# A four-layer sequence kernel on one core: experts in steps of 512 tokens, with state space work issued between them

**Profiler page.** One profiled execution on the slowest core, in us unless ns is written; L12 is line 12 of the kernel. 1 busy time (PEld: TensorE's weight loads), 2 busy tenths in 40 slices (PEclk: granted clock), 3 DMA queues, 4 the chain that ended last, 5 costly groups with the idle time before them and its releaser, 6 DMA issues.

```text
span 1850.8 us, 27533 instructions
## 1 busy us (share of the span) xinstructions
PE 1692.7 (91%) x9088; PEld 1423.2 (77%) x9088; DVE 1063.4 (57%) x2619; ACT 816.2 (44%) x1841; POOL 680.4 (37%) x553
## 2 busy tenths in 40 slices
PE   7999999999999799999899986788478999999996
PEld 6989999989898578887688874566366888778885
DVE  5777777777777743334533358988966333353334
ACT  5555555555555343334333335544233343334342
POOL 1000000100010055555555532787623555545552
PEclk9999999999999799999999996889679999999999
DMA  4000000000100043333233311111301343433331
GB/s 137 1 24 24 0 23 0 23 23 0 52 0 1 24 143 115 103 119 99 84 114 104 118 33 60 61 53 61 83 9 62 99 119 106 112 104 119 108 111 54
DMA packets 43018, 124.10 MB, mean 67 GB/s; under 512 B 6225, under 2 KB 10321, under 8 KB 41810
## 3 DMA queue, kind: packets, MB, share of 16 engines
q1 hardware_dynamic: 42962, 123.40, 21.9%
HBM read 120.79 MB, written 2.59 MB: 67 GB/s over the span
## 4 chain that ended last, share of the span: by engine, by line
PE 72%; DVE 11%; issue 6%; ACT 5%; POOL 4%; DMA 1%; DVEq 0%; POOLq 0%; SPq 0%; ACTq 0%
PE psum L254 69%; PE psum L1633 2%; POOL mix L903 2%; POOL mix_lo L891 1%; DVE x L217 1%; DVE stats L198 1%; ACT p_sb L1385 1%; DVE mix L1035 1%; POOL l_gated_comb L572 1%; ACT v_hi L1367 1%; DVE l_act_sb L631 1%; DVE v_lo L1466 1%; DVE s_sb L1478 1%; ACT l_act_hi L589 1%; DVE x L652 0%
## 5 line engine op out<-in xcount | busy, mean ns | idle before, releaser
L572 POOL TENSOR_TENSOR l_gated_comb<-l_gated,l_comb 128x512 f32<-128x512 f32 x204 | 265.3, 1300 | 468.1 <-ACT l_gated L585 468.1
L631 DVE TENSOR_TENSOR l_act_sb<-psum,l_gated_comb 128x512 f32<-128x512 f32 x204 | 141.0, 691 | 398.2 <-POOL l_gated_comb L572 398.1
L254 PE MATMUL psum<-xT_hi,l_fw_hi 128*128 128x512 f32 x816 | 325.2, 399 | 1.7 <-DVE l_choice L467 1.7
L254 PE MATMUL psum<-xT_lo,l_fw_hi 128*128 128x512 f32 x816 | 323.9, 397 | 0.0
L254 PE MATMUL psum<-xT_hi,l_fw_lo 128*128 128x512 f32 x816 | 323.6, 397 | 0.0
L589 ACT ACTIVATE l_act_hi<-l_act_sb 128x512 fp32r<-128x512 f32 x204 | 128.9, 632 | 396.3 <-DVE l_act_sb L631 396.3
L633 DVE TENSOR_TENSOR l_act_lo<-l_act_sb,l_act_hi 128x512 fp32r<-128x512 f32 x204 | 143.9, 705 | 151.1 <-ACT l_act_hi L589 151.1
L557 POOL TENSOR_TENSOR l_fw_lo<-l_fw_raw,l_fw_hi 128x512 fp32r<-128x512 f32 x204 | 208.3, 1021 | 50.8 <-ACT l_fw_hi L551 50.8
L1330 POOL TENSOR_TENSOR aw_lo<-aw_raw,aw_hi 128x512 fp32r<-128x512 f32 x32 | 41.1, 1287 | 505.5 <-ACT aw_hi L1361 505.5
L585 ACT ACTIVATE l_gated<-psum 128x512 f32<-128x512 f32 x204 | 121.9, 597 | 152.1 <-PE psum L254 152.0
L254 PEld LDWEIGHTS psum<-xT_hi,l_fw_hi 128*128 128x128 f32 x816 | 155.6, 191 | 36.6 <-issue 1.8
(11 more groups left out here) (219 smaller groups left out, 4019.5 us busy)
## 6 DMA issues: line engine op xcount, KB each, us to landing
l_fw_raw<-l_w SPq DMA_DIRECT2D x102, 384.0 KB, 4.3
l_comb<-l_comb_dram SPq DMA_DIRECT2D x72, 256.0 KB, 3.9
l_comb<-l_comb_dram SPq DMA_DIRECT2D x40, 384.0 KB, 3.6
decay_all<-decay_dram SPq DMA_DIRECT2D x32, 384.0 KB, 3.5
aw_raw<-attn_w SPq DMA_DIRECT2D x8, 1024.0 KB, 4.8
l_comb<-l_comb_dram SPq DMA_DIRECT2D x40, 128.0 KB, 3.4
l_comb<-ones_dram SPq DMA_DIRECT2D x16, 256.0 KB, 4.4
l_comb<-l_comb_dram SPq DMA_DIRECT2D x8, 448.0 KB, 3.7
```

The source lines that it names most:

```text
L254: last = nc.tensor.matmul(out_ap, w, m, start=start and n == 0, stop=stop and n == len(pairs) - 1, **kw)
L572: pool.tensor_tensor(gated_comb[:, c, :], gated[:, c, :], comb[:, buf, c * BANK:(c + 1) * BANK], ALU.mult).then_inc(f["gated_comb_ready"], 1)
L631: dve.tensor_tensor(act_sb[:, c, :], psum[:, U_BANK + c, :], f["gated_comb"][:, c, :], ALU.mult).then_inc(f["act_ready"], 1)
```

**Timings so far.**

| | us |
|---|---|
| time, median of 3 runs | 1848.22 |
| lowest, highest | 1847.54, 1850.29 |
| span of the profiled execution | 1850.8 |
| PE busy in it | 1692.7 (91%) |
| DVE busy | 1063.4 (57%) |
| ACT busy | 816.2 (44%) |
| POOL busy | 680.4 (37%) |
| HBM read, written | 120.79 MB, 2.59 MB |

**Reference program.**

```
f0  attention, 16 heads of 128, causal softmax over 256, output summed over the heads
f1  g, u = x @ wg[e], x @ wu[e];  sum over e of combine[e] * (silu(g) * u) @ wd[e]  + shared expert
    32 experts of width 96 (top 6, sigmoid), shared width 192
f2  state space mixer: in_proj to gate, h, B, C, dt; causal convolution of 4 taps and silu;
    y = (C B^T * decay) @ (h * dt) + D * h; y * silu(gate), rms norm, out_proj
f3  as f1: 16 experts of width 176 (4 groups, best 2, then top 4, softmax), shared width 352
```

**Modification.**

- **Order.** Both expert layers become one sequence of 204 steps, a hidden tile for a quad (512 tokens, two sequences) each, quad after quad. The layer norms, the gating and the whole mixer are cut into pieces placed at fixed steps, beside steps of other quads: pair p of the mixer begins at step 33, 65, 97 or 129, and each head's products stand two steps apart.
- **Weights.** The hi and lo halves are made once, in attention groups 0 to 6, 8 items of 128x768 in each (51 are expert tiles, 4 are in_proj). They are stored to DRAM, and each step loads them: 786,432 bytes (4 KB a partition for gate and up, 2 KB for down).
- **Down projection.** The activations are now the stationary operand and 256 weight columns move: 12 matmuls of 256 columns in place of 6 of 512. The result is token-major; the turn back (64 transposes at the end of each half) is gone.
- **Combine weights.** They multiply after `silu(g) * u` rather than before the product with u, not at all for the shared tiles. Expert rows are ordered so that one broadcast block serves 3 (first layer) or 11 (second) tiles.
- **Buffers.** Gate and up have one PSUM bank each, not two.

```diff
+STEPS = QUADS * (L0["tiles"] + L1["tiles"])
+LAG = 2
...
+FRONT = 33, 65, 97, 129
+NORM0 = None, 1, 10, 19
+NORM1 = 28, 54, 82, 115
...
+        w_split = dram("w_split", [ITEMS, P, 3 * 2 * PART])
...
-        def experts_tensor(f, hooks, second_norm, transposed):
...
-            def down(n, c, buf, first, last_tile):
-
-                s = n * CHUNKS + c
-                if c == 0:
-                    pe.wait_ge(f["d_split"], n + 1)
-                for lows in range(2):
-                    pe.wait_ge((f["act_lo_ready"] if lows else f["act_hi_ready"]), s + 1)
-                    for d in range(DC):
-                        w = slice(WD + d * P, WD + (d + 1) * P)
-                        pairs = passes(fw_hi[:, buf, w], fw_lo[:, buf, w], act_hi[:, c, :], act_lo[:, c, :])
-                        pairs = (pairs[0], pairs[2]) if not lows else pairs[1:2]
-                        last = chain(psum[:, Y_BANK + d * CHUNKS + c, :], pairs, start=first and lows == 0, stop=last_tile and lows == 1,
-                                     skip_group_check=True)
-                last.then_inc(f["down_done"], 1)
...
-        def ssm_schedule():
...
+                    n = SPLITS * g + k
+                    split_store(n, k)
+                    if not isinstance(g, int) or n + 2 < ITEMS:
+                        raw_load(n + 2, k)
+                    if k == 1:
...
+            def gu_load(s):
+                if s >= GU_RING:
+                    sp.wait_ge(u_ready, s - GU_RING + 1)
+                sp.dma_start(gu_w[:, s % GU_RING].rearrange("p j s w -> p j (s w)").bitcast(F32), parts(item(s), 0, 2)).then_inc(gu_loaded[s % GU_RING], 16)
...
+            def comb_load(k):
+                f, q, m, _, _ = COMBS[k]
+                n = f["rows"]
+                if k >= 2:
+                    sp.wait_ge(comb_done, combed(COMBS[k - 2][4]))
+                sp.wait_ge(comb_stored, 16 * (QUADS * f["layer"] + q + 1))
+                for e in range(P // n):
+                    src = comb_dram[f["layer"]][m * (P // n) + e, q * BANK:(q + 1) * BANK]
+                    sp.dma_start(comb[e * n:(e + 1) * n, k % 2, :], src.partition_broadcast(n)).then_inc(comb_loaded[k % 2], 16)
...
+            def split_low(g, k):
+                pool.wait_ge(split_hi, SPLITS * g + k + 1)
+                pool.tensor_tensor(split_stage[:, k % 2, :, 1, :], raw_stage[:, k % 2, :].rearrange("p (j w) -> p j w", j=3),
+                                   split_stage[:, k % 2, :, 0, :].bitcast(F32), ALU.subtract).then_inc(split_lo, 1)
...
+            def combine(s):
+                pool.wait_ge(t_ready, s + 1)
+                pool.wait_ge(comb_loaded[comb_block(s) % 2], comb_landed(comb_block(s)))
+                pool.tensor_tensor(act_sb[:, s % 2, :], act_sb[:, s % 2, :], comb[:, comb_block(s) % 2, :], ALU.mult).then_inc(comb_done, 1)
...
+            def split_high(g, k):
+                act.wait_ge(raw_loaded[k % 2], 16 * ((SPLITS // 2) * g + k // 2 + 1))
+                wait(act, split_stored[k % 2], 16 * ((SPLITS // 2) * g + k // 2))
+                act.activation(split_stage[:, k % 2, :, 0, :], raw_stage[:, k % 2, :].rearrange("p (j w) -> p j w", j=3), ACT.Copy).then_inc(split_hi, 1)
...
+            def gate(s):
+                act.wait_ge(g_ready, s + 1)
+                wait(act, t_ready, s - 1)
+                act.activation(gated[:, s % 2, :], psum[:, G_BANK, :], ACT.Silu).then_inc(gated_ready, 1)
+
+            def high(s):
+                if shared(s):
+                    act.wait_ge(t_ready, s + 1)
+                else:
+                    act.wait_ge(comb_done, combed(s))
+                wait(act, down_done, s - 1)
+                act.activation(act_hi[:, s % 2, :], act_sb[:, s % 2, :], ACT.Copy).then_inc(act_hi_ready, 1)
+
...
+            def activate(s):
+                dve.wait_ge(u_ready, s + 1)
+                dve.wait_ge(gated_ready, s + 1)
+                wait(dve, act_lo_ready, s - 1)
+                dve.tensor_tensor(act_sb[:, s % 2, :], psum[:, U_BANK, :], gated[:, s % 2, :], ALU.mult).then_inc(t_ready, 1)
+
+            def low_half(s):
+                dve.wait_ge(act_hi_ready, s + 1)
+                wait(dve, down_done, s - 1)
+                dve.tensor_tensor(act_lo[:, s % 2, :], act_sb[:, s % 2, :], act_hi[:, s % 2, :].bitcast(F32), ALU.subtract).then_inc(act_lo_ready, 1)
+
+            def add_down(s):
...
+            def gate_up(s):
+                f, q, j = step(s)
+                pe.wait_ge(gu_loaded[s % GU_RING], 16 * (s // GU_RING) + 16)
+                if j == 0:
+                    pe.wait_ge(lnT_lo[2 * f["layer"]], DC * (q + 1))
+                if s == 0:
+                    pe.wait_ge(s_masked, LAST_UNIT)
+                wait(pe, gated_ready, s)
+                for i, bank, ready in ((0, G_BANK, g_ready), (1, U_BANK, u_ready)):
+                    if i:
+                        wait(pe, t_ready, s)
+                    pairs = []
+                    for c in range(DC):
+                        w, t = slice(c * P, (c + 1) * P), slice(q * BANK, (q + 1) * BANK)
+                        pairs += passes(gu_w[:, s % GU_RING, i, 0, w], gu_w[:, s % GU_RING, i, 1, w], xT_hi[:, c, t], xT_lo[:, c, t])
+                    chain(psum[:, bank, :], pairs).then_inc(ready, 1)
+
...
+            def down(s):
+                f, q, j = step(s)
+                last_tile = j == f["tiles"] - 1
+                pe.wait_ge(d_loaded[s % D_RING], 16 * (s // D_RING) + 16)
+                if j == 0:
+                    wait(pe, y_added, 2 * (QUADS * f["layer"] + q))
+                w_hi, w_lo = (d_w[:, s % D_RING, i, :] for i in range(2))
+                pe.wait_ge(act_hi_ready, s + 1)
+                for k in range(QUAD):
+                    t, to = slice(k * P, (k + 1) * P), psum[:, Y_BANK + k // 2, k % 2 * D:(k % 2 + 1) * D]
+                    a = act_hi[:, s % 2, t]
+                    chain(to, ((a, w_hi), (a, w_lo)), start=j == 0 and k % 2 == 0, stop=False, skip_group_check=True)
+                pe.wait_ge(act_lo_ready, s + 1)
+                for k in range(QUAD):
+                    t, to = slice(k * P, (k + 1) * P), psum[:, Y_BANK + k // 2, k % 2 * D:(k % 2 + 1) * D]
+                    last = chain(to, ((act_lo[:, s % 2, t], w_hi),), start=False, stop=last_tile, skip_group_check=True)
+                last.then_inc(down_done, 1)
...
+            def project(p, k):
+                n, part = IN_JOBS * p + k, slice(p * PT, (p + 1) * PT)
+                pe.wait_ge(in_loaded[n % IN_RING], 16 * (n // IN_RING) + 16)
+                pairs = []
+                for c in range(DC):
+                    w = slice(c * P, (c + 1) * P)
+                    pairs += passes(in_w[:, n % IN_RING, 0, w], in_w[:, n % IN_RING, 1, w], xT_hi[:, c, part], xT_lo[:, c, part])
+                chain(psum[:, proj_bank(k), :], pairs).then_inc(proj_ready, 1)
+
...
+            for s in range(STEPS + LAG):
+                if s < STEPS:
+                    gate_up(s)
+                if s >= LAG:
+                    down(s - LAG)
...
+                        gate_turn(L0, q)
+                for p in range(PAIRS):
+                    o = s - FRONT[p]
+                    if o == 0:
+                        if p:
+                            pe.wait_ge(silu_gate_ready, EJ * p)
...
+                    for hd in range(NH):
+                        if o == 15 + 2 * hd:
+                            products(p, hd)
+                    for w in range(EJ):
+                        if o == 16 + 4 * w:
+                            if w < 2:
+                                pe.wait_ge(h_tok_ready, 4 * p + 3 + w)
+                            else:
+                                pe.wait_ge(silu_gate_ready, EJ * p + w - 1)
+                            project(p, JOB_G + w)
+                    if o == 33:
+                        squares(p)
...
```

More of the change, by code:

```diff
@@ L40 @@
 TAKEN = -3e30
[L41 to L45, removed]
+L0 = dict(layer=0, experts=32, width=96, shared=192, top=6, rows=32, reuse=3)
+L1 = dict(layer=1, experts=16, width=176, shared=352, top=4, groups=4, top_groups=2, rows=16, reuse=11)
+LAYERS = L0, L1
+for _l in LAYERS:
+    _l["lead"] = -(-_l["shared"] // P)
+    _l["tiles"] = _l["lead"] + _l["experts"] * _l["width"] // P
+    _l["combs"] = _l["experts"] * _l["rows"] // P
 E, NH, HP, NS, TAPS = 512, 8, 64, 64, 4
@@ L53, with step, first_step, shared @@
 SSM_EPS = 1e-6
-def program(nc, x_rows, x_cols, attn_w, l0_gate, l0_w, l1_gate, l1_w, in_w, ssm_cols, out_w, out):
+ROW = 3 * P
+IN_JOBS = 11
+PART = 256
+IN_ITEM = L0["tiles"]
+L1_ITEM = IN_ITEM + -(-IN_JOBS // 3)
+SPLITS = 8
+ITEMS = SPLITS * (GROUPS - 1)
+assert L1_ITEM + L1["tiles"] <= ITEMS
+STEPS = QUADS * (L0["tiles"] + L1["tiles"])
+LAG = 2
+def step(s):
+    n = QUADS * L0["tiles"]
+    if s < n:
+        return L0, s // L0["tiles"], s % L0["tiles"]
+    return L1, (s - n) // L1["tiles"], (s - n) % L1["tiles"]
+def first_step(f, q):
```

(252 more changed lines are left out.)

1712 lines of the change are left out of this document (680 added, 1032 removed).

**Predicted.** TensorE was taken to bound the experts, and waits between engines the mixer. The terms summed as 1848 - 135 + 10 + 5 + 12 - 5 = 1735 us, range 1690 to 1790.

**Effect.** Faster: a run takes 8.8% less time than it did.

| | before | after |
|---|---|---|
| time, median of 4 runs | 1848.91 us | 1686.27 us |
| lowest, highest | 1847.54, 1850.29 | 1684.01, 1687.04 |
| span of the profiled execution | 1850.8 us | 1682.1 us |

The ratio is 0.9119, 95% interval 0.9106 to 0.9132: 162.6 us faster by the medians, 168.7 us between the two profiled spans.

What follows compares the result with a forecast made beforehand.

Steps and rivals of the forecast that it cites:

- The direction and its mechanism: Mixer: its matmuls move from a stage bound by engine waits to between expert steps at full clock; stretch saves 135 us.
- What the moved work costs beneath the steps: Between expert steps: 84 us of projection and output matmuls plus an estimated 86 us for the rest, about 170 us.
- held steps: Expert steps: single gate and up banks and mixer bursts on VectorE and GpSimd may hold TensorE some 12 us.
- the new down projection: Expert steps: 12 matmuls at 0.12 us instead of 6 at 0.23 add 0.04 to 0.06 us each, about 10 us.
- What the same work took before: Old kernel: mixer work with its waits fills what attention and expert chunks leave of 1850 us, about 325 us.
- 1850 - 645 - 859: Old kernel's 1850 us less attention (to about 645 us) and 204 chunks (859 us), put at about 325 us.
- the closing 20: End of the old kernel: closing norm and store, 20 of the about 325 us, subtracted in 325 - 170 - 20 = 135.
- Attention, slowed by 5 us through the splitting: Attention: splitting the weights there loads ScalarE and GpSimd and may slow it by 5 us.
- The strongest way to the other side: Expert steps: loads or hand-overs make each of 204 steps 0.8 us longer, time about 1900 us; slower given chance 0.05.

**Why the prediction was wrong.**

**The main cause, first.** The change took 162.6 us off (1848.91 to 1686.27 us), mainly because the mixer's matmuls stand between expert steps and not in a stage of their own. In the gap between the expert layers VectorE was busy for 84% of the time, and TensorE stood idle for 86 of 290.7 us and ran at a clock of 0.80; in the expert layers TensorE was nearly full and VectorE 39% busy. Run beneath the steps, the mixer costs 161 to 163 us, measured by leaving it out (1686.27 against 1523.69 us). By the two profiled spans, which lie 168.7 us apart, 129 us were saved on the gap, 33 in the expert stretches and 6.5 in the tail. With the mixer issued between the layers again, in the same pieces, the kernel took 1917.55 us, and its gap was 410 us long. The 33 and the 6.5 us hardly need the mixer beside the steps, for outside its gap that kernel too was shorter than the one before, by 54 us; which part of the change gives them (the norms between steps, the combine weights multiplied behind the product, the single split) was not run apart.

Point by point:

- *The direction and its mechanism* (mixer matmuls between expert steps, at full clock, instead of a stage of waits): right. The clock in the steps with the mixer is 1.00, and TensorE is busy for 566 of 572 us.
- *What the moved work costs beneath the steps:* forecast at 170 us for its matmuls, with 12 for held steps and 10 for the new down projection, 192 in all. The measured sum is 191.3 (161.5 for the mixer, 29.8 for norms and gates). That the totals meet is partly luck, as the parts do not. TensorE was busy for 183 us beyond the bare steps and not 170, it was held for 9 us and not 12, and the down projection costs 0 to 2 us and not 10: a step takes 4.19 us against 4.18 for a chunk before.
- *What the same work took before:* this step failed. The prediction put it at "about 325 us, 20 of them the closing norm and store" and so took 305 us as the base. The trace has 353.8, 49 us more. Its own terms, 1850 - 645 - 859, leave 346 and not 325; the closing 20 seem to have been taken off twice. That slip is 21 us. The base also began at 645 us, where the trace has the first expert matmul at 625.4: 20 us more. What lies between are the gate and up products of two chunks, which the 859 us already count, and waits at the start of the experts. A chunk at 4.19 us instead of 4.21 adds 4, the tail of 17 us instead of 20 adds 3, and the span of 1850.8 instead of 1850 adds 1. So the saving was forecast too small by the size of one term, not by a wrong mechanism, and this term is the 49 us by which 1735 was too high. The other differences cancel: 5 us at the start, 2 at the tail and 1 in the new cost on one side, and on the other the 6 us by which the profiled spans lie further apart than the medians, and 1 us in the starting time.
- *Attention, slowed by 5 us through the splitting:* not seen. The first step starts at 625.7 us, against 625.4 before, although ScalarE and GpSimd split 56 items of 128x768 there (GpSimd 1.84 us each).
- *The range:* its low end, 1690 us, lay 45 us below the likeliest value; an arithmetic slip of 21 us and a boundary read 20 us too late used up nearly all of it.
- *The strongest way to the other side* (0.79 MB a step at 185 GB/s holds the steps up): did not happen. The steps ran at 184 to 197 GB/s and a DMA share of 0.59 to 0.63, and the list of TensorE's waits in the changed kernel names no transfer. Making the split weights in each step instead costs 115.5 us, so the bytes are the cheaper choice here.
- *Other causes, as the runs left them:* 352 spare matmuls in the old mixer raised its clock from 0.80 to 0.88 at an unchanged 1848.83 us, so a clock higher by that much gives nothing there; a full clock was not reached. The price of a bare step did not change (4.19 against 4.18 us). What early splitting gives by itself, in the old order, was not run; it is what leaves GpSimd and ScalarE the room for the mixer.

The Trainium skill, page Perfetto Trace Analysis, section Optimization Strategy, says that where the busiest engine changes between regimes of a kernel, interleaving the regimes may help. This trace agrees: a gap of 290.7 us in which VectorE was the busiest engine gave way to 161.5 us inside a stretch where TensorE was. The same page, section Identifying the Most-Contended Engine, warns that matmul busy time is no good measure of how close a kernel is to its limit. Here TensorE was busy for 91% of the span before, and 163 us were still to be had.

**What to carry to other kernels.**

Two stages that keep different engines busy can take less time in the same stretch than one behind the other. The price of the moved stage came down here to about its matmuls (154 of 162 us), and what the move saves is the old length less that. Read the old length in the trace, from the first and last instruction on either side, and not as a remainder of rounded parts: here the sum for the new cost was right within 1 us and the old length wrong by 49. Before interleaving, clear the helper engines of work that can be done elsewhere: splitting the weights in every step (2.33 us of GpSimd, and a share of ScalarE) took back 115 of 163 us. And a control that undoes the order must be compared stretch by stretch: the one here was 68 us slower than the kernel before as a whole, and yet 54 us faster outside its gap.

**What the runs showed of the hardware.**

VectorE and GpSimd hold each other up in the overlapped stretch. A timeline of the changed kernel, both engines:

```profile
909.59 1.29 POOL L573 TENSOR_TENSOR square_sum<-square_sum,square 128x512 f32<-128x512 f32 x1
909.63 1.80 DVE L1036 TENSOR_TENSOR act_lo<-act_sb,act_hi 128x512 fp32r<-128x512 f32 x1
910.83 1.74 POOL L541 TENSOR_TENSOR act_sb<-act_sb,comb 128x512 f32<-128x512 f32 x1
911.35 2.83 DVE L1100 TENSOR_TENSOR_SCAN mix<-decay_all,start_row 128x768 f32<-128x768 f32 x1
912.53 3.30 POOL L563 TENSOR_TENSOR mix<-mix,gram 128x768 f32<-128x768 f32 x1
914.11 0.66 DVE L891 TENSOR_TENSOR xT_lo<-psum,xT_hi 128x512 fp32r<-128x512 f32 x1
```

`act_lo` takes 0.69 us with GpSimd idle (at 1670.04 us) and 1.80 here: it begins 0.04 us behind `square_sum`, and ends 0.55 us after that one's end at 910.88. The scan, 1.74 us at its shortest, takes 2.83, and ends 1.61 us after `act_sb` of GpSimd has. `mix` on GpSimd takes 3.30 us and ends 1.65 us after the scan; its mean rose from 2289 ns to 2951. Each looks like one that waits until the other engine is done and then runs. The Trainium skill, page SBUF — State Buffer, section Who interferes with whom, says that a VectorE instruction with two SBUF inputs contends with a GpSimd one that reads SBUF, and calls the ports that they share an exclusive lock. The three pairs of this trace agree; `xT_lo`, with one input in PSUM, takes 0.66 us inside `mix`, which agrees too.

The same wait stands in nearly every step, where it is easy to miss:

```profile
1505.12 0.68 DVE L1036 TENSOR_TENSOR act_lo<-act_sb,act_hi 128x512 fp32r<-128x512 f32 x1
1505.28 1.67 POOL L541 TENSOR_TENSOR act_sb<-act_sb,comb 128x512 f32<-128x512 f32 x1 [5.11 <-DVE act_sb L1031]
```

`act_sb` of GpSimd starts while `act_lo` runs and ends 1.15 us behind it. Its median over 184 is 1.67 us, where `square_sum`, an operation of the same shape written in place as well, has 1.30. So about 0.4 us of each `act_sb` looks like waiting for VectorE, and not work. All of it cost TensorE little here: of its waits those for `act_sb` add up to 1.7 us, for `act_hi` to 0.5 and for `mix_lo` to 0.7.
